# Down products one half further behind, three more halves as fp32r passes, both statistics ahead of centring

### What is the reference?

```python
# block 0: w1, w2, b1, b2, gamma, beta chosen by itok_B_0_8, one of 10 per sequence
h = relu(x @ w1 + b1)
y = x + h @ w2 + b2
x = x + (y - mean(y)) * rsqrt(var(y) + 1e-5) * gamma + beta
# block 1: eight experts and a shared one
expert_output = sum_e gating[b, e] * ((silu(x @ Wg[e]) * (x @ Wu[e])) @ Wd[e])
shared = (silu(x @ Sg) * (x @ Su)) @ Sd
out = x + (1 - sg) * expert_output + sg * shared
```

### What was edited?

- Halves 2, 3 and 17 have their down products made as three fp32r passes, with an added split of h and of the down weights (expert 1, and the second half of expert 8). The last half's split is done in two blocks.
- The down product of half g stands behind the up product of half g+3 for g up to 2, none behind half 6, and that of g behind g+4 from half 7 on; four are left behind the loop instead of three. There are six h buffers instead of five, four split ones instead of three.
- VectorE scales the input of expert 1 as well, and GpSimd's scaling and low parts move by a half; ScalarE's and VectorE's operations are put in another order inside a half.
- Ahead of the loop both statistics stand before the first centring, the second tile's adapter products ahead of the first gamma product, and the three filler matmuls between the two normalised products are gone.

```diff
--- before.py
+++ after.py
@@ -44,13 +44,13 @@
     assert D == P and TT * P == N and B * S == N and CHUNK * 4 <= 2048 and HALVES == 2
     assert TAIL == 64 and B * E >= P - TAIL and TAIL + L <= P
 
-    NP, NH, NW = 3, 5, 5
-    LAG = 3
-    WARM, FILL = 16, 3
-
-    SPLIT = [4, 5, 6, 7, 8, 9, 10, 11, 12, 13, 14, 15, 16]
+    NP, NH, NW = 3, 6, 5
+    LAG, LATER_FROM = 3, 6
+    WARM = 16
+
+    SPLIT = [2, 3, 4, 5, 6, 7, 8, 9, 10, 11, 12, 13, 14, 15, 16, 17]
     SPLIT_DOWN = sorted({g // HALVES for g in SPLIT})
-    NS = 3
+    NS = 4
 
     ctx = ExitStack()
     with ctx:
@@ -243,20 +243,25 @@
                 nc.gpsimd.tensor_tensor(rstd[:, t:t + 1], moments[:, t, 1:2], neg_half[:, 0:1], ALU.pow).then_inc(s_rstd, 1)
             pool.wait_ge(s_coef, 2)
             pool.wait_ge(s_x2T, TT)
-            for e in (1, 2):
+            def scale_input(e):
                 nc.gpsimd.tensor_tensor(by_batch(xs[:, e, :]), by_batch(x2T[:, :]), each_token(coef[:, e, :]),
                                         ALU.mult).then_inc(s_xs_pool, 1)
-            for g in range(G - 4):
+
+            def input_low(e):
+                pool.wait_ge(s_xshi, e)
+                nc.gpsimd.tensor_tensor(xs_lo[:, e, :], xs[:, e, :], xs_hi[:, e, :].bitcast(F32),
+                                        ALU.subtract).then_inc(s_xslo_pool, 1)
+
+            for g in range(G - 3):
                 e, half = divmod(g, HALVES)
                 pool.wait_ge(s_silu, g + 1)
                 pool.wait_ge(s_up, g + 1)
-                if half == 0 and e + 3 < EX:
-                    nc.gpsimd.tensor_tensor(by_batch(xs[:, e + 3, :]), by_batch(x2T[:, :]), each_token(coef[:, e + 3, :]),
-                                            ALU.mult).then_inc(s_xs_pool, 1)
-                elif half == 1:
-                    pool.wait_ge(s_xshi, e + 2)
-                    nc.gpsimd.tensor_tensor(xs_lo[:, e + 2, :], xs[:, e + 2, :], xs_hi[:, e + 2, :].bitcast(F32),
-                                            ALU.subtract).then_inc(s_xslo_pool, 1)
+                if g == 0:
+                    scale_input(2)
+                elif half == 1 and e + 3 < EX:
+                    scale_input(e + 3)
+                elif half == 0:
+                    input_low(e + 1)
 
         @block.scalar
         def _(act):
@@ -283,13 +288,24 @@
                 nc.scalar.activation(gu_hi[:, e % NW, m, :], gu_raw[:, e, m, :], ACT.Copy).then_inc(s_whi, 1)
 
             def input_high(e):
-                act.wait_ge(s_xs_pool, e)
+                if e == 1:
+                    act.wait_ge(s_xs, 2)
+                else:
+                    act.wait_ge(s_xs_pool, e - 1)
                 nc.scalar.activation(xs_hi[:, e, :], xs[:, e, :], ACT.Copy).then_inc(s_xshi, 1)
 
             def down_high(e):
                 act.wait_ge(s_dn[e], 16)
                 cols = split_cols(e)
                 nc.scalar.activation(dn_hi[:, SPLIT_DOWN.index(e), cols], dn_raw[:, e, cols], ACT.Copy).then_inc(s_dhi, 1)
+
+            def last_high(k):
+
+                n, cols = split_half(G - 1), BLOCKS[k]
+                act.wait_ge(s_h, G + k)
+                if k == 0:
+                    act.wait_ge(s_down, SPLIT[n - NS] + 1)
+                nc.scalar.activation(h_hi[:, n % NS, cols], h[:, (G - 1) % NH, cols], ACT.Copy).then_inc(s_hhi, 1)
 
             def h_high(g):
                 n = split_half(g)
@@ -308,25 +324,28 @@
             nc.scalar.activation(x2T_hi[:, :], x2T[:, :], ACT.Copy).then_inc(s_x2hi, 1)
             weight_high(1, 0)
             weight_high(1, 1)
+            input_high(1)
             silu_of(0)
-            input_high(1)
             silu_of(1)
-            input_high(2)
             weight_high(2, 0)
             weight_high(2, 1)
+            input_high(2)
             for g in range(2, G):
                 if g == G - 1:
-                    h_high(g - 1)
+                    h_high(g - 2)
                 silu_of(g)
-                if split_half(g - 1) is not None and g < G - 1:
-                    h_high(g - 1)
+                ready = g - 1 if g < LATER_FROM or g == G - 1 else g - 2
+                if g != LATER_FROM and split_half(ready) is not None:
+                    h_high(ready)
                 e, half = divmod(g, HALVES)
-                if half == 1 and e + 1 in SPLIT_DOWN:
-                    down_high(e + 1)
-                if half == 0 and e + 2 < EX:
+                if half == 0 and e in SPLIT_DOWN:
+                    down_high(e)
+                if half == 1 and e + 2 < EX:
                     input_high(e + 2)
                 if e + 2 < EX:
                     weight_high(e + 2, half)
+            last_high(0)
+            last_high(1)
 
         @block.vector
         def _(dve):
@@ -374,8 +393,8 @@
 
             dve.wait_ge(s_third, 2)
             normalise(0)
+            normalise(1)
             centre(0)
-            normalise(1)
             dve.wait_ge(s_ident, 1)
             diagonal(0)
             centre(1)
@@ -415,7 +434,9 @@
 
             dve.wait_ge(s_coef, 2)
             dve.wait_ge(s_x2T, TT)
-            nc.vector.tensor_tensor(by_batch(xs[:, 0, :]), by_batch(x2T[:, :]), each_token(coef[:, 0, :]), ALU.mult).then_inc(s_xs, 1)
+            for e in (0, 1):
+                nc.vector.tensor_tensor(by_batch(xs[:, e, :]), by_batch(x2T[:, :]), each_token(coef[:, e, :]),
+                                        ALU.mult).then_inc(s_xs, 1)
             dve.wait_ge(s_x2hi, 1)
             nc.vector.tensor_tensor(x2T_lo[:, :], x2T[:, :], x2T_hi[:, :].bitcast(F32), ALU.subtract).then_inc(s_x2lo, 1)
             weight_low(1, 0)
@@ -427,19 +448,27 @@
             weight_low(2, 1)
             for g in range(2, G - 1):
                 product_of(g)
-                if split_half(g - 1) is not None:
-                    h_low(g - 1)
                 e, half = divmod(g, HALVES)
-                if half == 0 and e in SPLIT_DOWN:
-                    down_low(e)
                 if e + 2 < EX:
                     weight_low(e + 2, half)
-            h_low(G - 2)
+                ready = g - 1 if g < LATER_FROM else g - 2
+                if g != LATER_FROM and split_half(ready) is not None:
+                    h_low(ready)
+                if half == (0 if e == EX - 1 else 1) and e in SPLIT_DOWN:
+                    down_low(e)
+            h_low(G - 3)
             dve.wait_ge(s_down, G - NH)
             dve.wait_ge(s_silu, G)
             for k, cols in enumerate(BLOCKS):
                 dve.wait_ge(s_up, G + k)
                 product(G - 1, cols, k)
+            h_low(G - 2)
+
+            n = split_half(G - 1)
+            for k, cols in enumerate(BLOCKS):
+                dve.wait_ge(s_hhi, n + 1 + k)
+                nc.vector.tensor_tensor(h_lo[:, n % NS, cols], h[:, (G - 1) % NH, cols], h_hi[:, n % NS, cols].bitcast(F32),
+                                        ALU.subtract).then_inc(s_hlo, 1)
 
             dve.wait_ge(s_down, G)
             nc.vector.tensor_tensor(result[:, :], down_ps[:, 0:N], x2T[:, :], ALU.add).then_inc(s_result, 1)
@@ -478,9 +507,9 @@
             def token_major(t):
                 nc.tensor.matmul(y_ps[t][:, 0:D], x_in[:, tok(t)], ident[:, :], start=True, stop=False)
 
-            def adapted(t):
-
-                for i in range(KA):
+            def adapted(t, units):
+
+                for i in units:
                     if i == 1:
                         pe.wait_ge(s_hid_mid, 1)
                     else:
@@ -488,7 +517,8 @@
                     if i == KA - 1:
                         pe.wait_ge(s_hid_b2, 1)
                     mm = nc.tensor.matmul(y_ps[t][:, 0:D], hid[:, i, tok(t)], w2_in[:, i, :], start=False, stop=i == KA - 1)
-                mm.then_inc(s_y, 1)
+                if i == KA - 1:
+                    mm.then_inc(s_y, 1)
 
             def gamma_of(t):
                 nc.tensor.matmul(gamma_ps[t][:, 0:D], onehot[:, tok(t)], tables_in[:, 1, :],
@@ -504,18 +534,18 @@
                 nc.tensor.matmul(x2T_ps[t][:, 0:P], centered[:, t, :], diag[:, t, :], start=False, stop=True).then_inc(s_x2T_ps, 1)
 
             token_major(0)
+            pe.wait_ge(s_w2, 16)
+            adapted(0, (0, 1))
             token_major(1)
-            pe.wait_ge(s_w2, 16)
-            adapted(0)
+            adapted(0, (2,))
+            adapted(1, (0, 1, 2))
             pe.wait_ge(s_tables, 16)
             pe.wait_ge(s_onehot, 1)
             gamma_of(0)
-            adapted(1)
             gamma_of(1)
             plus_beta(0)
             plus_beta(1)
             plus_norm(0)
-            busy(FILL)
             plus_norm(1)
 
             def three(ps, a_hi, a_lo, b_hi, b_lo, first=True, last=True):
@@ -561,20 +591,22 @@
                     pe.wait_ge(s_dlo, place + 1)
                     pe.wait_ge(s_hlo, n + 1)
                     for k in range(PAIR):
+                        if g == G - 1:
+                            pe.wait_ge(s_hlo, n + 1 + k)
```

(14 more changed lines are left out.)

### What does the profiler show before the change?

How to read it: one execution, slowest core, us unless ns; L and a number is a source line. 1 busy time by engine, 2 the same in 40 slices (tenths; PEclk the granted TensorE clock), 3 DMA queues, 4 the chain that set the end, 5 groups by cost and what they waited for, 6 DMA issues and landing times.

```text
span 54.5 us, 1350 instructions; the slowest of 8 cores (53.5 to 54.5 us)
## 1 busy us (share of the span) xinstructions
PE 50.2 (92%) x374; PEld 46.7 (86%) x374; DVE 40.9 (75%) x79; ACT 35.2 (65%) x71; POOL 15.1 (28%) x28
## 2 busy tenths in 40 slices
PE   1996999999999999999999999999999999999900
PEld 1663789779889999999999999999999999999700
DVE  0202664828999999998999999999999988578030
ACT  0064062239999958499799899999989564680000
POOL 3820001608595635052240414424015000000000
DMA  0299999999989999999810000000000000000002
GB/s 0 33 250 270 229 289 302 329 286 313 305 292 365 322 355 274 305 387 341 319 54 14 0 0 6 0 0 0 0 0 0 12 0 0 0 0 6 0 0 96
DMA packets 3051, 7.84 MB, mean 144 GB/s; under 512 B 346, under 2 KB 612, under 8 KB 3044
## 3 DMA queue, kind: packets, MB, share of 16 engines
q1 hardware_dynamic: 3024, 7.74, 45.4%
q10 hardware_dynamic: 20, 0.01, 0.1%
HBM read 7.62 MB, written 0.13 MB: 142 GB/s over the span
## 4 chain that ended last, share of the span: by engine, by line
PE 86%; DMA 7%; issue 1%; DVE 1%; DVEq 0%
PE down_ps L576 8%; DMA small_in<-in_small 7%; PE up_ps L522 7%; PE gate_ps L522 7%; PE gate_ps L523 7%; PE gate_ps L524 7%; PE up_ps L524 7%; PE up_ps L523 7%; PE down_ps L524 6%; PE down_ps L522 6%; PE down_ps L523 6%; PE gate_ps L531 3%; PE up_ps L550 3%; PE gate_ps L460 3%; PE up_ps L490 2%; PE gate_ps L490 1%
## 5 line engine op out<-in xcount | busy, mean ns | idle before, releaser
L277 ACT ACTIVATE silu<-gate_ps 128x512 f32<-128x512 f32 x18 | 10.7, 596 | 4.3 <-PE gate_ps L524 4.1
L394 DVE TENSOR_TENSOR h<-up_ps,silu 128x512 f32<-128x512 f32 (+1 forms) x18 | 12.0, 669 | 1.3 <-ACT silu L277 1.2
L390 DVE TENSOR_TENSOR gu_lo<-gu_raw,gu_hi 128x512 fp32r<-128x512 f32 x16 | 11.7, 739 | 0.2
L522 PE MATMUL gate_ps<-x2T_hi,gu_hi 128*128 128x256 f32 x32 | 9.9, 311 | 0.0
L283 ACT ACTIVATE gu_hi<-gu_raw 128x512 fp32r<-128x512 f32 x16 | 9.8, 622 | 0.0
L413 DVE TENSOR_TENSOR h_lo<-h,h_hi 128x512 fp32r<-128x512 f32 x13 | 9.1, 699 | 0.3 <-issue 0.3
L523 PE MATMUL gate_ps<-x2T_hi,gu_lo 128*128 128x256 f32 x32 | 9.0, 280 | 0.0
L524 PE MATMUL gate_ps<-x2T_lo,gu_hi 128*128 128x256 f32 x32 | 8.9, 278 | 0.0
L522 PE MATMUL up_ps<-xs_hi,gu_hi 128*128 128x256 f32 x31 | 8.8, 283 | 0.0
L258 POOL TENSOR_TENSOR xs_lo<-xs,xs_hi 128x256 fp32r<-128x256 f32 x7 | 5.8, 835 | 10.5 <-ACT silu L277 10.5
L524 PE MATMUL up_ps<-xs_lo,gu_hi 128*128 128x256 f32 x31 | 8.7, 281 | 0.0
(11 more groups left out here) (95 smaller groups left out, 87.7 us busy)
## 6 DMA issues: line engine op xcount, KB each, us to landing
gu_raw<-in_gate_up SPq DMA_DIRECT2D x9, 512.0 KB, 11.0
dn_raw<-in_down SPq DMA_DIRECT2D x9, 256.0 KB, 14.4
small_in<-in_small SPq DMA_DIRECT2D x1, 329.5 KB, 3.9
w_in<-in_w SPq DMA_DIRECT2D x1, 192.0 KB, 4.0
outT<-result SPq DMA_DIRECT2D x1, 128.0 KB, 1.7
tables_in<-in_tables ACTq DMA_DIRECT2D x1, 10.0 KB
```

The lines of the kernel that those rows point to most:

```text
L277: nc.scalar.activation(silu[:, g % NP, :], gate_ps[g % NP][:, :], ACT.Silu).then_inc(s_silu, 1)
L390: nc.vector.tensor_tensor(gu_lo[:, e % NW, m, :], gu_raw[:, e, m, :], gu_hi[:, e % NW, m, :].bitcast(F32), ALU.subtract).then_inc(s_wlo, 1)
L394: nc.vector.tensor_tensor(h[:, g % NH, cols], up_bank(g, k)[:, cols], silu[:, g % NP, cols], ALU.mult).then_inc(s_h, 1)
L522: nc.tensor.matmul(ps, a_hi, b_hi, start=first, stop=False)
```

### What were the times without the change?

| | us |
|---|---|
| time, median of three runs | 58.04 (56.82 to 58.17) |
| the profiled execution's own time | 56.29 |
| its span, first to last instruction, slowest core | 54.5 |
| TensorE matmuls busy | 50.2 (92%) |
| VectorE busy | 40.9 (75%) |
| ScalarE busy | 35.2 (65%) |
| GpSimd busy | 15.1 (28%) |

### Did it help?

Run time went up by 3.2%.

The changed kernel takes 59.09 us (median of six runs, 58.28 to 59.94), the kernel before 56.78 us (median of six, 56.03 to 58.17). The ratio, 1.032 with a 95% interval of 1.022 to 1.042, is smaller than that of these medians, as it leaves out executions in a slower state; three of the changed kernel are left, at 58.28 to 58.37. It is slower, and even its fastest execution lies above the forecast range.

A forecast was written before the change was run, and what follows sets the result against it. The prediction took TensorE, busy for 92% of the span, as the bound. Gains of 0.42 and 0.2 us less 0.4 of waits made about 0.2 us less; it forecast 57.0 us, between 55.9 and 58.2.

The forecast's parts named there:

- TensorE's gain, 0.42 us from three halves as fp32r passes: Down products of halves 2, 3 and 17: 0.72 us each as three fp32r passes, not 0.86, saving 0.42 us on TensorE.
- 0.2 us ahead of the loop: Ahead of the loop: second statistics moved up and filler matmuls gone, estimated to save 0.2 us.
- The waits, 0.4 us in all: TensorE waiting on VectorE at halves 7 to 9 and ahead of the last two down products: 0.4 us lost.
- VectorE's price: VectorE in the loop: seven operations of 0.60 us without idle time, 4.21 us for a pair of halves.
- The added work on VectorE: Extra h_lo, dn_lo and scaled input ahead of the steady part, about 2.1 us, and 1.3 us of low parts at the end.
- The strongest way to the other side: In the loop VectorE never catches up, every down product waits, some 1.3 us lost, time near 58.8 us; slower given 0.13.
- The sum: Whole kernel: 0.42 + 0.2 - 0.4, about 0.2 us less than before, below 2%.

### Why was the prediction wrong?

The prediction was 57.0 us, between 55.9 and 58.2, and most likely within 2%; measured were 59.09 us, and a ratio of 1.032 to the kernel before. The main cause: low parts on VectorE (the subtractions that leave the second operand of a split: h_lo of the products, gu_lo and dn_lo of the gate-up and down weights) and GpSimd's operations came to run at the same time. Most of these meetings held a low part up by 0.4 to 0.56 us on an engine that had little time to spare, and TensorE then waited for late low parts ahead of nine down halves (ten on one core), 2.5 to 3.3 us in all. With GpSimd's later operations left out of the changed kernel, and VectorE's work all there, the loop from first gate product to result took 39.8 to 39.9 us on three of four cores; with them 42.0 to 42.9; in the kernel before 40.15. The loops here and below are those of cores whose mean granted TensorE clock was 0.99 or more.

- **TensorE's gain, 0.42 us from three halves as fp32r passes: right.** A half of down products took 0.72 us in the new form against 0.86 in the old.
- **0.2 us ahead of the loop: right in size, but smaller than what the cores differ by.** The shortest stretch from the first product to the first gate product was 6.18 us, against 6.38 before. The first gate pass behind it takes 0.07 us longer, so that 0.13 are left at the second pass. Most cores of the profiled executions took longer for this stretch, up to 6.86 us before and up to 7.28 after.
- **The waits, 0.4 us in all: wrong, and this is the step that failed.** They were 2.5 to 3.3 us, ahead of the down products of halves 5 to 11, 15 and 16; no gate product waited. That the kernel before waits for nothing in the loop missed 0.19 us ahead of its first up product with split operands, which the changed kernel does not have. With that, the loop adds up on core 2: 40.15 and 2.77 us of waits, less 0.42 and 0.19, make 42.31; measured were 42.32.
- **Inside that step the wrong term was VectorE's price.** It was taken as 0.60 us for any of its operations, with one pair of halves at 4.21 us, wherever GpSimd stood. Low parts read two operands from SBUF, and beside a GpSimd operation they took 0.9 to 1.24 us, most of them 1.08 or more, instead of 0.68: five to seven of them, 2.6 to 3.2 us a core; a pair of halves with one took 4.71. The Trainium skill has this in "SBUF — State Buffer", section "Who interferes with whom": a VectorE instruction with two SBUF inputs contends with a GpSimd instruction that reads SBUF, the ports that the two share are an exclusive lock, and the order of issue decides who is blocked. The traces agree: a product, with one operand in PSUM, kept its 0.68 to 0.69 us beside the same operations, and a GpSimd operation that came during a low part waited in its turn, 1.04 instead of 0.74 us.
- **The price was measured by itself.** The kernel before, with GpSimd held back to the end of each product from half 4 on and nothing else changed, got nine more low parts of 1.10 us or above, 1.8 us of waits and a loop of 41.95 us, 1.8 more.
- **The added work on VectorE, which the prediction put at 2.1 us and 1.3 at the end, fits.** All of it is in the kernel without late GpSimd operations, whose waits were 0.3 us on the three cores without a meeting. Taking 1.8 us of that work away (halves 2 and 3 as plain fp32 products) left the loop at 42.2.
- **The strongest way to the other side had the symptom and near enough the time, 58.8 us, but not the cause.** VectorE did not catch up and down products did wait for low parts. It put that down to work; it was 5 to 7 held-up operations, so that its nearness in time is luck.
- **The 57.0 itself is not the sum.** The sum gave 0.2 us less than the kernel before; 57.0 lies between the 56.29 and 58.04 us that were on record for it.

Which part of the change made them meet is less firmly shown. The likely one is a part that the prediction passed over: h_lo was put behind the low part of the gate-up weights. That low part waits for ScalarE's high part (VectorE idle for 0.51 and 0.24 us at halves 3 and 4 on core 2, 0.58 us at half 5 with halves 2 and 3 as plain products), and h_lo, which stood ahead of it in the kernel before, now stands behind that wait. GpSimd is released by the silu. In the kernel before it came beside the product or during the last low part ahead of it, waited that one out and ran beside the product; in the changed kernel VectorE was further behind (its product began 1.3 to 2.7 us after the end of the half's silu, halves 5 to 15 on core 2, against 0.2 to 0.6 in the kernel before on core 0), so that GpSimd ran beside another low part, and a low part held up leaves VectorE behind for the next silu too. With h_lo put back ahead, and nothing else changed, the median span of cores at a granted clock of 0.99 or more was 53.4 us (six cores, 52.9 to 55.2), against 56.1 in the changed kernel and 54.05 in the kernel before. The skipped down half and the added splits of halves 2 and 3 are not behind it: with the down products three halves behind throughout the loop was 43.1 us with these splits and 42.9 without them, six slow low parts in both. That the slow low parts are gone at such a clock once h_lo is ahead was not traced, and so the link from the exchange to them rests on the span and on the rows of the kernels without it.

The trace of the kernel before held the warning twice. Ahead of 18 us every core has two gu_lo of 1.10 us, each begun while GpSimd was scaling an input (timeline of core 0, GpSimd and VectorE):

```profile
17.24 1.03 POOL L254 TENSOR_TENSOR xs<-x2T,coef 128x256 f32<-128x256 f32 x1 [0.65 <-PE up_ps L524]
17.72 1.10 DVE L390 TENSOR_TENSOR gu_lo<-gu_raw,gu_hi 128x512 fp32r<-128x512 f32 x1
```

The price of a meeting could be read there, 0.42 us more than 0.68. And every GpSimd operation behind 23 us began beside a product or during the low part just ahead of one, and low parts that met the tail of one took 0.77 and 0.82 us instead of 0.68.

### What carries over to other kernels?

Where VectorE is as full as here, an operation of GpSimd that reads SBUF cost nothing only as long as it fell beside VectorE operations that read one operand from SBUF; look where its start lies against them, and treat that place as something that a change of order can lose. Be wary of an operation that waits for another engine ahead of one that is ready: by the reading above 0.5 us of idle time was enough to put GpSimd beside another operation, and each meeting then cost about as much again. If removing work from the full engine changes nothing (1.8 us gone, loop the same within the spread), look for what stretches its operations, by the longest of a group and not its mean.

### What had not been expected

- In these traces the two engines keep the phase they have come into. In the kernel before no low part behind 18 us is held up by more than 0.16 us; in the changed one meetings go on to the last GpSimd operation, and on cores at a granted clock of 0.99 or more neither less work nor another lag brings the first phase back.
- On cores with a mean granted clock of 0.86 to 0.87 the meetings can be absent: with halves 2 and 3 plain such cores had no slow low part at all (loop 44.7 to 45.4 us), while in the same execution two cores at 1.0 had five each (loop 42.2). VectorE's low parts take the same 0.68 to 0.69 us on both, so against TensorE's slower loop VectorE has more time to spare.
- With GpSimd released by the last VectorE operation ahead of the product, it began 0.20 us after that operation's end and 0.28 us after the product's start (21.82 against 21.62 and 21.54 us), too late to fit an operation of 0.74 us beside a product that holds VectorE for 0.60.
